# Local attention in blocks of 64 queries: probabilities divided before they are turned

## The edit

A unit is now one block of 64 queries for all eight heads. Two heads share the 128 partitions of a score block, each against its 128 keys, so a pair is 128 x 128 and a unit is four such blocks. VectorE divides the probabilities by their sums right after the exponentials (`norm`), then TensorE turns four blocks. One engine, in turn ScalarE or VectorE, copies a whole unit. The values are the stationary operand, so the results arrive by feature and are projected without a turn. `shifted` holds values moved by 64 tokens, filled by two DMAs a tile; GpSimd no longer fills `early`. Scores, turned probabilities, results and projections each have two banks of PSUM.

```diff
 # TensorE
         def scores(u):
+            if u >= 2:
+                pe.wait_ge(k.sem("lf_maxima"), unit + u - 1)
+            for c in range(PAIRS):
+                for h in range(2):
+                    rows = slice(h * HDL, (h + 1) * HDL)
+                    o = pe.matmul(k.ps[rows, u % 2, c * P:(c + 1) * P], b["qT"][rows, c, u * WINDOW:(u + 1) * WINDOW],
+                                  b["kT"][rows, c, P + (u - 1) * WINDOW:P + (u + 1) * WINDOW], start=True, stop=True)
+            o.then_inc(k.sem("lf_scores"), 1)
+
+        def turn_probs(u):
+            pe.wait_ge(k.sem("lf_normed"), unit + u + 1)
+            if u >= 2:
+                pe.wait_ge(k.sem(COPIED[u % 2]), (unit + u) // 2)
+            for c in range(PAIRS):
+                o = pe.transpose(k.ps[:, 2 + u % 2, c * P:(c + 1) * P], b["p"][:, u % 2, c, :], k.ident[:, :])
+            o.then_inc(k.sem("lf_probs_turned"), 1)
+
+        def values(u):
             t, half = divmod(u, 2)
...
+            pe.wait_ge(k.sem(COPIED[half]), (unit + u) // 2 + 1)
...
+            keys = b["v"][:, t + 1, :] if half else b["shifted"][:, t % SHIFTED, :]
+            for c in range(PAIRS):
                 for h in range(2):
...
+                    o = pe.matmul(k.ps[h * HDL:(h + 1) * HDL, 4 + t % 2, c * P + half * WINDOW:c * P + (half + 1) * WINDOW],
+                                  keys[:, (2 * c + h) * HDL:(2 * c + h + 1) * HDL],
+                                  b["pT"][:, half, c, h * WINDOW:(h + 1) * WINDOW], start=True, stop=True)
             o.then_inc(k.sem("lf_values"), 1)
-
-        def turn_out(t):
...
-        for u in range(2 * TILES):
+        for u in range(RUNS):
             turn_probs(u)
-            if u + 2 < 2 * TILES:
+            if u + 2 < RUNS:
                 scores(u + 2)
-            if u % 2 == 0 and u:
-                turn_out(u // 2 - 1)
-            values(u)
-            if u % 2 == 0 and u:
+            if u:
+                values(u - 1)
+            if u % 2 and u > 1:
                 project_out(u // 2 - 1)
 # ScalarE
         exps(0)
-        for u in range(2 * TILES):
-            if u + 1 < 2 * TILES:
+        for u in range(RUNS):
+            if u % 2 and u > 1:
+                out_copy(u // 2 - 1)
+            if u + 1 < RUNS:
                 exps(u + 1)
...
+            if u % 2 == 0:
+                copy(u)
 # VectorE
-        def out(t):
...
+        def norm(u):
+            total = b["sum"][:, u % 2, :]
+            v.wait_ge(k.sem("lf_probs"), unit + u + 1)
             v.reciprocal(total, total)
             v.drain()
...
+            v.tensor_tensor(b["p"][:, u % 2, :, :], b["p"][:, u % 2, :, :], bc(total, P), ALU.mult).then_inc(k.sem("lf_normed"), 1)
...
         maxima(0)
         maxima(1)
-        for u in range(2 * TILES):
-            copy(u)
-            if u + 2 < 2 * TILES:
+        for u in range(RUNS):
+            norm(u)
+            if u + 2 < RUNS:
                 maxima(u + 2)
             if u % 2:
-                if u > 1:
-                    add(u // 2 - 1)
-                out(u // 2)
+                copy(u)
+            elif u >= 4:
+                add(u // 2 - 2)
+        add(TILES - 2)
         add(TILES - 1)
```

More of the change, by code:

```diff
@@ L2021 @@
 CH = -(-HID // P)
-SEEN = WINDOW + P
+RUNS = TOKENS // WINDOW
+SHIFTED = 3
 HALF = DIM // 2
 TURN_HOME = (6, 7, 4, 5)
+COPIED = ("lf_probs_copied_act", "lf_probs_copied_dve")
 def local_layout(k):
@@ L2038, in local_layout @@
     b["b2"] = a.take(P)
-    b["mask"] = a.take(2, 2, SEEN)
+    b["mask"] = a.take(2, P)
     b["move"] = a.take(2, P)
@@ L2045, in local_layout @@
     b["v"] = a.take(1 + TILES, INNER)
-    b["early"] = a.take(2, PAIRS, P)
+    b["shifted"] = a.take(SHIFTED, INNER)
     temp = a.at
@@ L2054, in local_layout @@
     a.reset(temp)
[L2055 to L2060, removed]
+    b["s"] = a.take(2, PAIRS, P)
+    b["p"] = a.take(2, PAIRS, P)
+    b["pT"] = a.take(2, PAIRS, P)
+    b["negmax"], b["sum"] = a.take(2, PAIRS), a.take(2, PAIRS)
     b["oT"] = a.take(2, INNER)
@@ L2089, in local_sync @@
         for t in range(TILES):
[L2090 to L2095, removed]
+            sp.wait_ge(k.sem("lf_kept"), ll * TILES + t + 1)
+            if t >= SHIFTED:
+                sp.wait_ge(k.sem("lf_values"), ll * RUNS + 2 * (t - SHIFTED) + 1)
+            way = t % SHIFTED
+            for to, tile in ((0, t), (WINDOW, t + 1)):
+                sp.dma_start(b["shifted"][to:to + WINDOW, way, :], b["v"][WINDOW - to:P - to, tile, :])\
+                    .then_inc(k.sem(f"lf_early{way}"), 16)
 def local_pe(k, pe, m, n, ln):
@@ L2149, in local_pe @@
         pe.wait_ge(k.sem("lf_ffn_weights"), 80 * (ll + 1))
+        unit = ll * RUNS
         def scores(u):
-            t, half = divmod(u, 2)
             if u >= 2:
[L2154 to L2165, removed]
+                pe.wait_ge(k.sem("lf_maxima"), unit + u - 1)
[4 more added lines that the diff above has]
+                                  b["kT"][rows, c, P + (u - 1) * WINDOW:P + (u + 1) * WINDOW], start=True, stop=True)
@@ L2177, in turn_probs @@
+            if u >= 2:
+                pe.wait_ge(k.sem(COPIED[u % 2]), (unit + u) // 2)
+            for c in range(PAIRS):
+                o = pe.transpose(k.ps[:, 2 + u % 2, c * P:(c + 1) * P], b["p"][:, u % 2, c, :], k.ident[:, :])
             o.then_inc(k.sem("lf_probs_turned"), 1)
         def values(u):
[L2180 to L2191, removed]
+            t, half = divmod(u, 2)
+            pe.wait_ge(k.sem(COPIED[half]), (unit + u) // 2 + 1)
+            if half == 0:
+                way = t % SHIFTED
+                pe.wait_ge(k.sem(f"lf_early{way}"), 32 * (ll * len(range(way, TILES, SHIFTED)) + t // SHIFTED + 1))
+                if t >= 2:
+                    pe.wait_ge(k.sem("lf_out_copied"), tile + t - 1)
@@ L2192, in values @@
+            keys = b["v"][:, t + 1, :] if half else b["shifted"][:, t % SHIFTED, :]
+            for c in range(PAIRS):
                 for h in range(2):
-                    head = 2 * both + h
-                    o = pe.matmul(k.ps[:, 6, head * HDL:(head + 1) * HDL], b["pT"][:, u % 2, 3 * pair + 1 + h, :],
-                                  b["v"][:, t + 1, head * HDL:(head + 1) * HDL], start=False, stop=True, skip_group_check=True)
+                    o = pe.matmul(k.ps[h * HDL:(h + 1) * HDL, 4 + t % 2, c * P + half * WINDOW:c * P + (half + 1) * WINDOW],
+                                  keys[:, (2 * c + h) * HDL:(2 * c + h + 1) * HDL],
+                                  b["pT"][:, half, c, h * WINDOW:(h + 1) * WINDOW], start=True, stop=True)
@@ L2196, in values @@
             o.then_inc(k.sem("lf_values"), 1)
-        def turn_out(t):
[L2199 to L2204, removed]
         def project_out(t):
             pe.wait_ge(k.sem("lf_out_copied"), tile + t + 1)
+            if t >= 2:
+                pe.wait_ge(k.sem("lf_added"), tile + t - 1)
@@ L2208, in project_out @@
             for c in range(PAIRS):
-                o = pe.matmul(k.ps[:, 7, 0:P], b["oT"][:, t % 2, c * P:(c + 1) * P], b["wo"][:, c, :],
+                o = pe.matmul(k.ps[:, 6 + t % 2, 0:P], b["oT"][:, t % 2, c * P:(c + 1) * P], b["wo"][:, c, :],
                               start=(c == 0), stop=(c == PAIRS - 1))
@@ L2214, in local_pe @@
         scores(1)
-        for u in range(2 * TILES):
+        for u in range(RUNS):
             turn_probs(u)
-            if u + 2 < 2 * TILES:
+            if u + 2 < RUNS:
                 scores(u + 2)
-            if u % 2 == 0 and u:
-                turn_out(u // 2 - 1)
-            values(u)
-            if u % 2 == 0 and u:
+            if u:
+                values(u - 1)
+            if u % 2 and u > 1:
                 project_out(u // 2 - 1)
-        turn_out(TILES - 1)
+        values(RUNS - 1)
         project_out(TILES - 1)
@@ L2322, in exps, with copy @@
-            o.then_inc(k.sem("lf_probs"), 1)
+            a.wait_ge(k.sem("lf_maxima"), unit + u + 1)
+            if u >= 2:
+                a.wait_ge(k.sem("lf_probs_turned"), unit + u - 1)
+            for c in range(PAIRS):
+                o = a.activation(b["p"][:, u % 2, c, :], b["s"][:, u % 2, c, :], ACT.Exp, scale=-1.0,
+                                 bias=b["negmax"][:, u % 2, c:c + 1], accum_out=b["sum"][:, u % 2, c:c + 1])
+            o.then_inc(k.sem("lf_probs"), 1)
+        def copy(u):
+            a.wait_ge(k.sem("lf_probs_turned"), unit + u + 1)
+            if u >= 2:
+                a.wait_ge(k.sem("lf_values"), unit + u - 1)
+            a.activation(b["pT"][:, u % 2, :, :].rearrange("p c r -> p (c r)"), k.ps[:, 2 + u % 2, :], ACT.Copy)\
+                .then_inc(k.sem(COPIED[0]), 1)
@@ L2324, in out_copy @@
         def out_copy(t):
-            a.wait_ge(k.sem("lf_out_turned"), tile + t + 1)
+            a.wait_ge(k.sem("lf_values"), unit + 2 * t + 2)
             if t >= 2:
                 a.wait_ge(k.sem("lf_out_projected"), tile + t - 1)
```

(55 more changed lines are left out.)

## What the kernel has to compute

```python
HEADS = 8; DIM_HEAD = 64; WINDOW = 64; B, N = (2, 1024); QK_SCALE = 8.0
...
            bk, bv = (look_around(bk), look_around(bv))      # own window and the one before
...
            sim = jnp.einsum('bhwid,bhwjd->bhwij', bq, bk)
...
            mask = (i < j) | (i > j + WINDOW) | (j == -1)
            sim = jnp.where(mask, -jnp.finfo(sim.dtype).max, sim)
            attn = jax.nn.softmax(sim, axis=-1)
            out = jnp.einsum('bhwij,bhwjd->bhwid', attn, bv)
...
            x = x + o @ wo
```

## Where the time went without the edit

| | |
|---|---|
| median of 3 runs | 3983.21 us (3978.34 to 3993.75) |
| profiled execution | 3984.15 us, span 3982.4 us |
| mean granted TensorE clock | 0.878 of full |
| busy, whole span | TensorE 79%, VectorE 55%, ScalarE 40%, GpSimd 7% |
| first local attention loop | about 967 to 1106 us of the span |
| 1000 to 1040 us, inside it | TensorE 40.00 of 40 us, VectorE 23.08, ScalarE 26.49, clock 1.00 |

### Profiler output for the unedited kernel

One profiled execution on the slowest core, in us unless ns is written; L12 is line 12 of the kernel. 1 busy time (PEld: TensorE's weight loads), 2 busy tenths in 40 slices (PEclk: granted clock), 3 DMA queues, 4 the chain that ended last, 5 costly groups with the idle time before them and its releaser, 6 DMA issues.

```text
span 3982.4 us, 54357 instructions
## 1 busy us (share of the span) xinstructions
PE 3153.1 (79%) x18272; PEld 2043.9 (51%) x18272; DVE 2194.5 (55%) x5910; ACT 1586.4 (40%) x3901; POOL 292.9 (7%) x480
## 2 busy tenths in 40 slices
PE   4699999557977969997897796483529379899699
PEld 4444445536945944434684694482329334444344
DVE  1376765257557555766755754246434455566545
ACT  2466665235635623554554562021112112255322
POOL 2100000110000000000000000302030300011000
PEclk8899999778999988998898897696669689899699
DMA  4200000420000000000000001361017225000044
GB/s 147 89 1 1 1 1 1 131 86 2 10 20 2 10 16 1 1 1 30 4 8 20 2 9 56 112 181 62 3 72 210 60 69 122 23 1 1 3 103 111
DMA packets 105731, 177.38 MB, mean 45 GB/s; under 512 B 30336, under 2 KB 76288, under 8 KB 100864
## 3 DMA queue, kind: packets, MB, share of 16 engines
q1 hardware_dynamic: 96992, 156.70, 14.0%
q0 software_dynamic: 7424, 16.86, 1.4%
q10 hardware_dynamic: 1056, 0.52, 0.0%
HBM read 149.05 MB, written 20.53 MB: 43 GB/s over the span
## 4 chain that ended last, share of the span: by engine, by line
PE 67%; DVE 15%; POOL 4%; DMA 4%; issue 4%; ACT 3%; DVEq 2%; SPq 0%; ACTq 0%; POOLq 0%
PE ps L1588 6%; PE ps L936 5%; PE ps L1331 3%; PE ps L633 3%; PE ps L2158 3%; PE ps L645 3%; PE ps L658 3%; PE ps L950 3%; PE ps L964 3%; PE ps L1599 3%; PE ps L2194 3%; PE ps L2190 2%; POOL slots_in L333 2%; POOL arena L339 2%; PE ps L2176 2%
## 5 line engine op out<-in xcount | busy, mean ns | idle before, releaser
L950 PE MATMUL ps<-arena 32*128 32x512 f32 (+3 forms) x1024 | 328.5, 580 | 10.4 <-ACT arena L1068 10.2
L936 PE MATMUL ps<-arena 32*128 32x512 f32 (+3 forms) x1024 | 328.0, 594 | 10.0 <-DVE arena L1119 4.9
L1068 ACT ACTIVATE arena<-ps 128x512 f32<-128x512 f32 (+3 forms) x384 | 199.1, 549 | 275.1 <-DVE ps L1155 138.3
L2319 ACT ACTIVATE arena<-arena 128x192 f32<-128x192 f32 x512 | 226.4, 443 | 137.9 <-DVE arena L2452 137.9
L1588 PE MATMUL ps<-xT,arena 128*128 128x512 f32 x544 | 255.1, 592 | 1.4 <-ACT arena L233 1.4
L763 DVE TENSOR_REDUCE arena<-ps 128x2 f32<-128x1024 f32 x128 | 156.8, 1225 | 124.9 <-PE ps L633 124.6
L2134 PE MATMUL ps<-ident,arena 128*128 128x128 f32 x1024 | 145.8, 301 | 92.2 <-DVE arena L2438 88.4
L2134 PEld LDWEIGHTS ps<-ident,arena 128*128 128x128 f32 x1024 | 133.5, 210 | 138.1 <-DVE arena L2438 137.8
L2452 DVE CUSTOM_DVE_ANT_0 arena<-ps,arena 128x192 f32<-128x192 f32 x512 | 152.4, 354 | 88.6 <-PE ps L2158 69.1
L936 PEld LDWEIGHTS ps<-arena 32*128 32x128 f32 x1024 | 146.1, 197 | 106.5 <-DVE arena L1122 61.3
L2124 PE MATMUL ps<-arena,xT 128*128 128x512 f32 x384 | 182.2, 617 | 12.6 <-DMA arena<-in_lf_scales 7.9
(11 more groups left out here) (308 smaller groups left out, 6899.8 us busy)
## 6 DMA issues: line engine op xcount, KB each, us to landing
arena<-in_l_w SPq DMA_DIRECT2D x80, 512.0 KB, 4.2
arena<-gates_dram SPq DMA_DIRECT2D x64, 512.0 KB, 6.5
arena<-in_l_w SPq DMA_DIRECT2D x48, 514.0 KB, 4.5
arena<-slots_in SPq DMA_DIRECT2D x32, 256.0 KB, 3.1
arena<-in_l_w SPq DMA_DIRECT2D x34, 192.0 KB, 2.4
slots_out<-arena SPq DMA_DIRECT2D x20, 260.0 KB, 5.7
arena<-arena SPq DMA_DIRECT2D x68, 64.0 KB, 2.1
slots_in<-arena POOLq DMA_DIRECT2D x16, 256.0 KB, 10.6
```

What stands on the lines that cost most here:

```text
L936: pe.matmul(k.ps[:, MAX_BANKS[mm % len(MAX_BANKS)], 0:cols], b["q"][group(j), g, bt * SEQ + t * P:bt * SEQ + (t + 1) * P], b["k"][group(j) ...
L950: o = pe.matmul(k.ps[:, bank, first:SEQ], b["k"][group(j), g, bt * SEQ + t * P:bt * SEQ + (t + 1) * P], b["q2"][group(j), it % 2, first:SE ...
L1068: a.activation(to[:, first:SEQ], k.ps[:, bank, first:SEQ], ACT.Exp).then_inc(k.sem("fa_exp"), 1)
L2319: o = a.activation(b["p"][:, u % 2, h, :], b["s"][:, u % 2, h, :], ACT.Exp, scale=-1.0, bias=b["negmax"][:, u % 2, h:h + 1], accum_out=b[" ...
```

## Forecast, written ahead of the run

A ring of waits without overlap was taken to bound the changed loop: 4.21 us a unit, 8.42 a tile, 36 us more over 64 tiles, plus some 15 us for clock and pipeline filling; predicted 4035 us, range 4000 to 4105.

## Timing with the edit

The edit hardly moved the run time (-0.31%).

The changed kernel takes 3977.85 us (median of 15 runs, 3960.94 to 3982.64) against 3988.22 us (15 runs of the kernel before, 3978.34 to 3995.04). The ratio is 0.9969, 95% interval 0.9959 to 0.9979: 0.3% less, about 12 us (10 us by the medians). The forecast was 4035 us, a loss.

What follows compares the result with a forecast made beforehand.

Steps and rivals of the forecast that it cites:

- the slower steady part: Local attention loop, 64 tiles: 8.42 us a tile, 0.56 more than before, 36 us in all.
- TensorE's uninterrupted work: Local attention loop before the change: TensorE runs without a gap at full clock, 7.86 us a tile.
- a ring of waits: Changed attention loop: norm(u), turn(u), scores(u+2), maxima(u+2), norm(u+1) follow each other, nothing overlaps; 4.21 us a unit.
- The ring's length: One round of the changed loop: product, hand-overs, turn, scores, maxima, copy or add; sum 4.21 us a unit.
- The product with its reciprocal: VectorE's division in each round: reciprocal and 128x512 product, 0.96 us.
- copy or add: End of each round: a copy of 512 columns (0.69 us) or an add (0.28), on average 0.49.
- the scores in 64x64 quadrants: TensorE's scores in each round: 16 records instead of 12, in two quadrants, estimated at 1.15 us against 1.03.
- the turn of four blocks: TensorE's turn in each round: 4 blocks instead of 6, 0.44 us for 0.66.
- The clock and the filling of the pipeline: Attention loops: TensorE idles a quarter of the time, its granted clock falls; some 15 us with filling the pipeline.
- The forecast's fear for the clock: Changed attention loop: TensorE's granted clock falls where it idles, part of the some 15 us added.
- The strongest way to the other side: Scores' two quadrants wholly side by side: scores 0.7 us, round 3.76, tile 7.52, end near 3961; no own chance given.

## Afterwards

### Why the prediction was wrong

The main cause of the measured 12 us gain is that the change made the loop's steady part slower and its entry and end cheaper, and the second is larger: over the four loops of one profiled execution +21 us against -28, with 2 us from a clearing that is gone; what is left to the measured 12 us (10 by the medians) is within the spread of the runs. With TensorE kept busy ahead of the loops in both kernels, the same count makes the loops of the changed one 7 us longer, and its median is 5 us longer. The forecast saw the slower steady part and took entry and end for a further loss.

**What bounds the loop.** The forecast said that TensorE's uninterrupted work was the limit before, and that afterwards a ring of waits would be: the division on VectorE releases the turn, the next scores stand behind that turn, the maxima wait for the scores, and the next division stands behind the maxima. That was right and is shown: a tile went from 7.86 us, all TensorE, to 8.19 on average, which passes between the two engines, and issuing the scores ahead of the turn, with the same work, brought it to 5.58 us and the kernel from 3977.85 to 3811.97 us.

**The ring's length.** The forecast had 4.21 us a round, the trace 4.08. The product with its reciprocal was 0.86 us for 0.96, copy or add 0.40 on average for 0.49, the scores in 64x64 quadrants 1.04 for 1.15. Against these the turn of four blocks was 0.66 for 0.44, which the forecast had scaled down from 0.66 for six. The time does not go with the number of blocks: in the kernel before the four blocks of the results already took 0.58 us in a busy queue, and with the scores issued ahead of the turn four took 0.59 to 0.63. In all the steady part cost 21 us and not 36, a size that alone would not have turned the sign.

Two sentences of the Trainium skill bear on the scores. "TensorEngine Tiling (Array Packing)", section Key Properties, says that different tiles of the array can load weights and multiply in parallel. The trace of the changed kernel agrees: within a group of scores two records start 6 ns apart and the next two 109 ns later. The 16 records of 128 columns in quadrants take 1.04 us, 65 ns each, where the eight records of the projection in the kernel before, on the full array, take 0.95 us, 119 ns each. "TensorE: Matmul & The Clock Gate", section LDWEIGHTS, says that a weight load's time goes with its columns and not with its rows. The matmuls here agree on the rows: loads of 64 columns have a mean of 138 ns (64 rows) and 141 ns (128 rows), loads of 128 columns 195 ns (64 rows) and 193 to 200 ns (128 rows). The columns are not all of it, as twice as many take 1.4 times as long, and the loads of the transposes, also of 128 columns, have means of 140 to 152 ns.

**The clock and the filling of the pipeline.** This is the step that failed. The forecast added 15 us, on the ground that TensorE would idle a quarter of the time and lose clock, and for filling the pipeline. TensorE did idle, 0.9 and 1.6 us in turn, once in each round, and was busy 13.5 to 14.2 of 20 us. Yet the granted clock of the steady loop stayed at 1.00, the upper of its two levels, but for one short stretch in the last of the four passes. Entry and end together cost 28 us less than before, where the forecast had them cost more, so the sign of this term was wrong as well. What had to be asked is what the entry and the end cost the kernel before: 47.9 us over four loops, 12 a loop, which a sum of 64 steady tiles leaves out.

- The cold entry costs the engine-bound loop more. In the kernel before TensorE idles 2.41 us ahead of its first turn, its granted clock falls to 0.50, and the first three units of the first loop took 5.6, 5.9 and 5.7 us where 3.9 is normal. The ring holds only 1.7 us of TensorE's work in 4.1, so its first rounds took 5.0, 4.3, 4.4 and 5.6 us. With TensorE kept busy by transposes that nothing reads, the kernel before got 19 us shorter (3987 to 3968) and its loops 18.6 us, the loops of the changed one 4.3: 14 of the 28 us by these runs. This is rather too much, as the filled loops of the changed kernel kept some 6 us of low clock (one group of scores a pass took 1.97 us for 1.09, and the third pass lost 2.2 us more at its start); with these counted the clock's share is about 9 us, an estimate.
- The rest, 14 us by the filled runs and about 19 by that estimate, has nothing to do with the clock at the entry. The trace puts it at the end: the last round has no scores and maxima to wait for and took 1.2 to 1.6 us where a full one takes 4.1, and from the last turn to the last add it is 4.9 us and not 6.9 to 7.7, as results by feature need neither a division nor a turn. The entry gives 0.5 us a loop back, since the first turn now waits for a division. Together this is some 4.6 us a loop, 18 in all four. No run isolated this part; it is read from the timelines.

**The division alone.** The forecast made the earlier division the cost, the new blocks the gain. With the division alone put ahead of the turn in the kernel before, the time rose by 214 us to 4201.77. The blocks of 128 keys, the missing turn of the results, the single copy a unit, the later values and the second banks of PSUM together pay back 224; their shares were not measured. The forecast's fear for the clock came true there: TensorE idled 1.9 us in about every second round, the granted clock of the loop was 0.82 to 0.83 over its first 80 us, and a tile took 11.7 us in the middle of the loop on average, where two units at the upper level took 9.8.

**The strongest way to the other side** was named as quadrants that run side by side, with scores of 0.7 us and an end near 3961 us. They did run side by side, but the scores took 1.04 us: eight pairs of records 109 ns apart, and the last pair's own 0.27 us. The gain came by another way, which was not on the list.

### What to carry to other kernels

Count a loop from its first to its last instruction, and compare the part outside the steady rounds on its own: with 16 tiles a pass, entry and end were 12 us a loop, and what the change took off them (7 us) outweighed a loss of 0.3 us a tile. A loop bound by TensorE paid for a cold entry in full (rounds of 5.9 us for 3.9), the one bound by a ring only with TensorE's share of the round (5.6 us for 4.3). When the work of one engine moves ahead of another's, draw the ring through both program orders; here issuing the scores ahead of the turn was worth 166 us, fourteen times the change itself.

### What the runs showed of the hardware

- In the changed loop TensorE idled 0.9 and 1.6 us in turn and kept the clock of 1.00 at 67 to 71% busy; in the loop with the division alone it idled 1.9 us in about every second round, and some of the turns that take 0.82 us took 1.54, the clock of the stretch being 0.82 to 0.83 at 83% busy. A lower busy share alone did not lower the clock. In the fourth pass of the changed kernel, where TensorE once idled 1.85 us for 1.58, the next scores took 1.65 us for 1.09 and the granted clock of 2290 to 2295 us was 0.66. What the length of an idle stretch does by itself was not tried.
- Transposes that nothing reads raised the granted clock of the entry (960 to 980 us) from 0.67 to 1.00.
- Two quadrants of the array that share neither rows nor columns ran side by side for four-byte numbers, with results in one bank of PSUM: two records start 6 ns apart and the next two 109 ns later, 65 ns a record of 128 columns against 119 ns on the full array.
- Ahead of nearly each group of scores, and of each group of values, in quadrants or half arrays, the weight load sat idle for 0.17 us at the upper clock without a wait that the profile shows (in the kernel after 21.1 us in 120 places ahead of scores, 22.4 us in 124 ahead of values), right after records of another shape.
